# Decoder block on one core: the values product alternates the two sequences, the x2 transpose changes bank, and VectorE copies half of the product

**Profile.** The page is one execution under the profiler, slowest core; times in us unless marked ns, Lnnn a source line. Parts: engine busy times, 40 slices in busy tenths (PEclk is TensorE's granted clock), DMA queues, the critical chain, the costliest instruction groups (busy, mean ns, idle before and its releaser), DMA issues.

```text
span 325.8 us, 10523 instructions
## 1 busy us (share of the span) xinstructions
PE 295.7 (91%) x3918; PEld 242.2 (74%) x3918; DVE 244.7 (75%) x676; ACT 196.9 (60%) x420; POOL 108.7 (33%) x179
## 2 busy tenths in 40 slices
PE   7899899999999999999999999999999888978660
PEld 6767787787778778877887788768886678867540
DVE  0676496969696969697878787878787897477675
ACT  1656475656565656575656565656556837697830
POOL 4013313332343243424341434152515041144253
PEclk9799999999999999999999999999999999999995
DMA  7440075000100010001000100010000002413111
GB/s 217 117 119 18 0 178 160 18 2 18 35 17 0 16 32 16 0 16 32 16 0 16 32 16 0 16 32 16 10 6 16 2 0 82 183 68 121 51 42 48
DMA packets 20215, 14.55 MB, mean 45 GB/s; under 512 B 4768, under 2 KB 18208, under 8 KB 20192
## 3 DMA queue, kind: packets, MB, share of 16 engines
q1 hardware_dynamic: 19648, 13.77, 14.1%
q10 hardware_dynamic: 416, 0.29, 0.3%
q0 software_dynamic: 128, 0.20, 0.3%
HBM read 9.51 MB, written 1.06 MB: 32 GB/s over the span
## 4 chain that ended last, share of the span: by engine, by line
PE 70%; DVE 10%; issue 7%; ACT 4%; POOL 3%; DMA 2%; POOLq 2%; DVEq 1%; SPq 0%; ACTq 0%
PE SC L1071 8%; PE TR L1248 8%; PE AV L1028 8%; PE AV L1225 7%; PE AV L1029 6%; PE AV L1030 6%; PE G L1098 4%; PE G L1036 4%; DVE s L693 3%; PE TR L1283 3%; PE TR L1036 3%; DMA w<-in_WqT 2%; PE G L1109 1%; POOL x L595 1%; PE G L1028 1%
## 5 line engine op out<-in xcount | busy, mean ns | idle before, releaser
L577 POOL TENSOR_TENSOR rs<-ve,half 128x1 f32<-128x1 f32 x16 | 8.8, 549 | 116.1 <-DVE ve L849 116.1
L556 POOL TENSOR_TENSOR p<-s,rc 128x512 f32<-128x512 f32 x32 | 33.4, 1043 | 40.5 <-DVE rc L682 40.5
L316 ACT ACTIVATE Y<-AV 128x512 f32<-128x512 f32 x48 | 28.6, 597 | 25.1 <-PE AV L1030 23.6
L1225 PE MATMUL AV<-pt,V 64*64 64x64 f32 x1024 | 30.5, 221 | 3.1 <-issue 3.1
L1071 PE MATMUL SC<-Y,xts 128*64 128x256 f32 x256 | 31.4, 386 | 1.8 <-DVE s L693 1.1
L1248 PE MATMUL TR<-wo,at 128*64 128x128 f32 x512 | 31.5, 276 | 1.5 <-ACT at L407 1.5
L1225 PEld LDWEIGHTS AV<-pt,V 64*64 64x64 f32 x1024 | 28.5, 135 | 5.5 <-issue 4.4
L1248 PEld LDWEIGHTS TR<-wo,at 128*64 128x64 f32 x512 | 27.6, 137 | 4.3 <-ACT at L407 3.3
L1028 PE MATMUL AV<-xhi,mhi 128*128 128x256 f32 x96 | 30.3, 316 | 0.0
L320 ACT ACTIVATE V<-AV 128x512 f32<-128x512 f32 x32 | 19.1, 596 | 18.1 <-PE AV L1030 17.5
L1029 PE MATMUL AV<-xlo,mhi 128*128 128x256 f32 x96 | 27.2, 283 | 0.0
(11 more groups left out here) (172 smaller groups left out, 746.1 us busy)
## 6 DMA issues: line engine op xcount, KB each, us to landing
wsel<-w SPq DMA_DIRECT2D x14, 257.0 KB, 2.3
ctxt<-in_ctxT SPq DMA_DIRECT2D x8, 128.0 KB, 2.3
xk<-in_x SPq DMA_DIRECT2D x8, 128.0 KB, 2.1
w<-in_W SPq DMA_DIRECT2D x1, 1024.0 KB, 5.8
wsel<-in_W2T SPq DMA_DIRECT2D x1, 1024.0 KB, 5.8
out_x<-x SPq DMA_DIRECT2D x16, 64.0 KB, 1.5
xt_in<-in_xTr SPq DMA_DIRECT2D x7, 128.0 KB, 2.6
xts<-in_xT SPq DMA_DIRECT2D x7, 128.0 KB, 2.2
```

What stands on the lines that cost most here:

```text
L316: A(Y[:, :, u, :], y_bank(u).rearrange("p (a t) -> p a t", a=2), ACT.Copy).then_inc(s["y_sb"], 1)
L556: pl.tensor_tensor(p1[:, js, :, :].rearrange("p j b k -> p (j b) k"), s1[:, js, :, :].rearrange("p j b k -> p (j b) k"), rc1[:, js, :].rea ...
L1225: last = mm(AV[par * S:(par + 1) * S, b, j * S:(j + 1) * S], V[rows, c, h * HD:(h + 1) * HD], pt1[rows, j, par * S:(par + 1) * S], start=T ...
```

**Old kernel.**

- median of 3 runs: 328.44 us (327.83 to 329.89)
- profiled execution: time: 327.61 us
- profiled execution: span of the instructions: 325.8 us
- mean granted TensorE clock: 0.983 of full speed
- busy: TensorE, its weight loads, VectorE, ScalarE, GpSimd: 91%, 74%, 75%, 60%, 33%
- chain that ended last, share by TensorE, VectorE, ScalarE: 70%, 10%, 4%

**Computes.**

```python
x = layernorm(x + self_attention(x))           # 16 heads of 64, relative position bias, softmax over 64 keys
x = layernorm(x + local_cross_attention(x, ctx)) # 16 heads of 8, windows of 32, causal, mask
# one expert of 8 per sequence, picked from the last token's routing logits
h = gelu(x @ W1[sel] + b1[sel])
x = layernorm(x + x + 0.3 * ((h @ W2[sel] + b2[sel]) @ Wo + bo))
```

**Patch.** The values product loops over heads outside and over the two sequences inside, so neighbouring matmuls read different halves of the input rows; both banks of AV are complete at its end. ScalarE copies bank 0 of AV to `at`, VectorE bank 1, placed between its second bias add of tile t+1 and the `padding` operation; the product with Wo waits for both. In the odd steps of the loop (and in step 1) the x2 transpose is written to the second bank of G instead of AV, and the values product there no longer waits for its copy. The cross-attention scores (line 1283 before) take the row groups inside and the sequences outside.

```diff
@@ ScalarE, step
                 if not isinstance(t, int) or t >= 2:
-                    x2t_out(t - 2, AV[:, 0, :])
+                    x2t_out(t - 2, G[:, 1, :] if odd and fill else AV[:, 0, :])
...
-                for b in range(2):
-                    act.wait_ge(s["av_ps"], 2 * t + b + 1)
-                    A(at[:, :, b, :], AV[:, b, :].rearrange("p (j q) -> p j q", j=J), ACT.Copy
-                      ).then_inc(s["at_sb"], 1)
+                act.wait_ge(s["av_ps"], 2 * t + 1)
+                A(at[:, :, 0, :], AV[:, 0, :].rearrange("p (j q) -> p j q", j=J), ACT.Copy).then_inc(s["at0_sb"], 1)
@@ VectorE, step
                     bias1(t + 1, 1)
                 if nxt and not fill:
                     route_logits(0, G[:, 1, :])
+                dve.wait_ge(s["av_ps"], 2 * t + 2)
+                v.tensor_copy(at[:, :, 1, :], AV[:, 1, :].rearrange("p (j q) -> p j q", j=J)).then_inc(s["at1_sb"], 1)
                 if prev:
                     padding(t - 1)
@@ TensorE, step
-            def x2_transpose(t):
+            def x2_transpose(t, bank):
                 pe.wait_ge(s["x2_ok"], t + 1)
-                nc.tensor.transpose(AV[:, 0, 0:P], x2s[:, :], ident[:, :]).then_inc(s["x2t_ps"], 1)
+                nc.tensor.transpose(bank[:, 0:P], x2s[:, :], ident[:, :]).then_inc(s["x2t_ps"], 1)
...
                     elif odd:
-                        pe.wait_ge(s["y_sb"], 8 * (q + 1) + 7)
+                        pe.wait_ge(s["vbd_ok"], 2 * (t + 1))
                     else:
                         pe.wait_ge(s["v_sb"], 4 * q + 3)
-                    x2_transpose(t - 2)
+                    x2_transpose(t - 2, G[:, 1, :] if odd and fill else AV[:, 0, :])
...
                 pe.wait_ge(s["v_sb"], 4 * (q + 1))
-                need(pe, s["x2t_sb"], t - 1)
+                if odd and fill:
+                    pe.wait_ge(s["y_sb"], 8 * (q + 2))
+                else:
+                    need(pe, s["x2t_sb"], t - 1)
...
-                for b in range(2):
-                    rows = slice(b * S, (b + 1) * S)
-                    for j in range(J):
-                        if b == 0 and j % 4 == 0:
-                            pe.wait_ge(s["pt1_sb"], 2 * t + j // 4 + 1)
-                            apart(pe, s["wait_apart"])
-                        for par in range(2):
-                            h = 2 * j + par
+                for j in range(J):
+                    if j % 4 == 0:
+                        pe.wait_ge(s["pt1_sb"], 2 * t + j // 4 + 1)
+                        apart(pe, s["wait_apart"])
+                    for par in range(2):
+                        h = 2 * j + par
+                        for b in range(2):
+                            rows = slice(b * S, (b + 1) * S)
                             last = mm(AV[par * S:(par + 1) * S, b, j * S:(j + 1) * S],
                                       V[rows, c, h * HD:(h + 1) * HD], pt1[rows, j, par * S:(par + 1) * S],
                                       start=True, stop=True)
-                    last.then_inc(s["av_ps"], 1)
+                            if j == J - 1 and par == 1:
+                                last.then_inc(s["av_ps"], 1)
...
                             pe.wait_ge(s["vbd_ok"], 2 * (t + 1))
+                            if odd and fill:
+                                need(pe, s["x2t_sb"], t - 1)
                     transposes(G, s2_block, free2, s["pt2_ps"])
-                pe.wait_ge(s["at_sb"], 2 * (t + 1))
+                pe.wait_ge(s["at0_sb"], t + 1)
+                pe.wait_ge(s["at1_sb"], t + 1)
...
-                for g in range(RG):
...
-                    dims = slice(g * 32, (g + 1) * 32)
-                    for b in range(2):
-                        last = mm((TR, SC)[g // 2][b * S:(b + 1) * S, g % 2, 0:RG * S], qs[dims, b * S:(b + 1) * S],
-                                  kbd[dims, b, :, :].rearrange("p j k -> p (j k)"), start=True, stop=True)
-                    if g % 2 == 1:
-                        last.then_inc(s["s2_ps"], 1)
+                for gg in range(2):
...
+                    apart(pe, s["wait_apart"])
                     for b in range(2):
+                        for g in (2 * gg, 2 * gg + 1):
+                            dims = slice(g * 32, (g + 1) * 32)
+                            last = mm((TR, SC)[gg][b * S:(b + 1) * S, g % 2, 0:RG * S], qs[dims, b * S:(b + 1) * S],
+                                      kbd[dims, b, :, :].rearrange("p j k -> p (j k)"), start=True, stop=True)
+                    last.then_inc(s["s2_ps"], 1)
```

More of the change, by code:

```diff
@@ L196, in build @@
             xt_ld xk_ld ctx_ld xhi_ok xlo_ok xts_ld y_ps y_sb v_ps v_sb kt_ps kt_sb vx_ps vbd_ok kbd_ok
-            s1_ps s1_in s1_mx s1_sub s1_exp s1_sum s1_rc p1_ok pt1_ps pt1_sb av_ps at_sb wo_ps
+            s1_ps s1_in s1_mx s1_sub s1_exp s1_sum s1_rc p1_ok pt1_ps pt1_sb av_ps at0_sb at1_sb wo_ps
             z1_ok st1_ok mv1_ok ve1_ok rs1_ok x1_ok x1b_ok x1t_ps x1t_sb q_ps q_ok
@@ L1273, in step @@
                 pe.wait_ge(s["kbd_ok"], 2 * (t + 1))
-                for g in range(RG):
-                    if g == 2 and nxt:
+                for gg in range(2):
+                    if gg == 1 and nxt:
                         pe.wait_ge(s["s1_in"], 2 * t + 4)
-                    elif g == 2:
+                    elif gg == 1:
                         pe.wait_ge(s["lg_sb"], 2)
-                    if g % 2 == 0:
-                        apart(pe, s["wait_apart"])
-                    dims = slice(g * 32, (g + 1) * 32)
+                    apart(pe, s["wait_apart"])
                     for b in range(2):
-                        last = mm((TR, SC)[g // 2][b * S:(b + 1) * S, g % 2, 0:RG * S], qs[dims, b * S:(b + 1) * S],
-                                  kbd[dims, b, :, :].rearrange("p j k -> p (j k)"), start=True, stop=True)
-                    if g % 2 == 1:
-                        last.then_inc(s["s2_ps"], 1)
+                        for g in (2 * gg, 2 * gg + 1):
[3 more added lines that the diff above has]
+                    last.then_inc(s["s2_ps"], 1)
                 if fill and not odd:
```

**Effect.** The kernel now needs 1.5% more time.

| | before | after |
|---|---|---|
| median, timed again together | 328.13 us (4 runs) | 333.48 us (4 runs, 332.18 to 334.51) |
| ratio | | 1.0148, 95% interval 1.0099 to 1.0197 |
| profiled execution: time, span | 327.61, 325.8 us | 332.62, 330.8 us |
| mean granted TensorE clock | 0.983 | 0.969 |
| busy share TensorE, VectorE, ScalarE | 91%, 75%, 60% | 88%, 77%, 57% |

A forecast was written before the change was run, and what follows sets the result against it. The prediction took TensorE as the engine that ends last almost everywhere in a step. From 328.4 us it took off 1.4 us for seven pairs of steps and 1.0 us for the scores, giving 326.0 us, range 320.0 to 332.5.

The forecast's parts named there:

- The values product: Values product on TensorE: alternating input-row halves makes neighbouring products overlap, from 1.91 us to about 1.0 us.
- The odd step: Odd step: the 0.51 us wait before the values product goes too; about 0.7 us of gain is left.
- The even step: Even step: VectorE's copy delays the next tile's exponential; the values product's gain is lost and 0.5 us more.
- The scores: Cross-attention scores, reordered: may give 0.06 us in each of 16 steps, 1.0 us in all.
- The sum: Whole kernel: 328.4 us less 2.4 us, from pairs of steps and reordered scores, gives 326.0 us.
- the pairs: Even and odd step together: a pair gains 0.2 us, seven pairs 1.4 us.
- The strongest way to slower: Values product stays at 1.9 us, VectorE's copy waits for it; pair loses 0.9 us, 335 us; slower by over 1%: 0.24.

**Why the prediction was wrong.**

**The main cause.** The kernel became slower (5.35 us by the medians, 5.0 us by the spans of the profiled executions) because the copy put on VectorE opens a gap of about 1.3 us on TensorE in each even step. In three of these steps the clock falls behind the gap, which makes about 4.2 us together: steps 10, 12 and 14 took 18.42, 18.23 and 19.79 us, and with the gap filled by spare products, all else as changed, 17.02, 17.02 and 18.16 us. Over 10 runs the kernel so filled took 1.003 of the kernel before, the change as made 1.015. The delay itself nearly cancels against the odd steps: +0.83 us and -0.72 us in the middle of the loop.

**The values product.** I expected the alternation of the sequences to bring it from 1.91 to about 1.0 us. It took 1.16 us: the mechanism was right, the size a little off. The Trainium skill, "TensorEngine Tiling (Array Packing)", section "Tiling Modes", says that different tiles of the array can load weights and multiply in parallel; this trace agrees, with the 1.16 us, for neighbours on different halves of the rows. Neighbours that differ only in the half of the columns are different tiles too, and took 1.91 us.

**The odd step.** The prediction gave it a gain of 0.7 us, because x2's copy no longer holds the bank and ScalarE's later work doesn't stand behind the delayed exponential. It measured 0.72 us (15.18 instead of 15.90 us). The rows bear the reasons out: the 0.51 us wait ahead of the values product is gone, the transposes behind it now wait 0.20 us for the second exponential, and VectorE's residual add starts 2.30 us behind the start of the product with Wo instead of 2.01 us. With the copy back on ScalarE the odd step keeps 0.4 us, so the split copy is worth about 0.3 us there. How the 0.4 us divide between the alternation and the new bank of the x2 transpose was not tried.

**The even step.** I named the right chain: VectorE's copy delays the maxima and subtractions, these the exponential, and ScalarE empties the transposed probabilities only after it. But I put its price at 0.5 us; it was 0.83 us. VectorE waits for the end of the values product and starts the copy at 159.46 us, not at 159.28 us, where its bias add ended before the change, and the copy takes 0.69 instead of 0.65 us. And the forecast let only 0.5 of its 0.65 us reach TensorE, while all of the 0.86 us by which the exponential starts later did. With ScalarE copying both halves the even step took 16.18 us, as before the change (16.19 us), and the kernel 326.55 us, 0.991 of the kernel before, so the copy alone is the cost. With the copy left on VectorE and only ScalarE's order turned round, so that it empties the transposed probabilities ahead of the exponential, the even step took 15.52 us and the kernel 320.69 us, 0.974 of the kernel before.

**The scores.** I added 1.0 us of gain for the reordered cross-attention scores. VectorE's wait for these scores, ahead of its first mask add, was 0.44 or 0.45 us in every step of the loop before the change and after it: the reordering gave nothing.

**The clock: the step of the sum that failed.** The sum priced the even step's lost time at full clock only. It had the gap in it, as "the product starts later", and didn't ask what idle time does to TensorE. The granted clock was full in every stretch of the loop before; behind the gaps of steps 10, 12 and 14 it stood near half (0.50 to 0.61 in stretches of two microseconds), 1.2 instead of 2.4 GHz, for between 3 and 4 us each. The Trainium skill, "TensorE: Matmul & The Clock Gate", section "HAM oscillation — how this bites in real kernels", describes waits between bursts of products that bring the clock down each time; this trace agrees in kind, but here waits of only 1.28 to 1.48 us did it, and not each time. That the tighter values product did it is ruled out: in the loop of the profiled executions no clock fell with the same product, when the gap was filled, when ScalarE's order was turned round, or when ScalarE made both copies. Why gaps of 1.27 to 1.30 us left the clock full in steps 4, 6 and 8 stays open.

In numbers, where the query of step 15 is ready: the changed kernel is 4.97 us behind. Of these the clock falls are 4.2 us; the seven pairs of steps without them add 1.0 us, and the first two steps take off 0.25 us. Forecast had been -2.4 us in all: -1.4 us for the pairs, -1.0 us for the scores, and nothing for the clock.

**The strongest way to slower** that I named, a values product that stays at 1.9 us, didn't happen; its time of 335 us was near the measured 333.48 us for another reason, by luck.

**What to carry to other kernels.**

Splitting the emptying of a result between two engines pays only if what stands behind the copy on each of them can wait: follow the delayed operation through the next engine's program order, and turn that order round where a ready copy stands behind a late operand (here worth 4% of the time against the change as made). The Trainium skill, "TensorEngine Tiling (Array Packing)", section "PSUM Bottleneck", advises using both engines for this; here that cost 0.83 us in an even step in one order and, in the other, the even step gained 0.67 us. And price new idle time on TensorE twice: by its length, and by what the following products take at the lower clock, which can be more (1.2 to 1.6 us in each of three steps here) than the gap cost by itself (0.83 us).

**What the runs showed of the hardware.**

Gaps of 1.28, 1.28 and 1.48 us in otherwise dense work were followed by a fall of TensorE's granted clock from full to half, and with the gaps filled it did not fall there. Three gaps of 1.27 to 1.30 us before 190 us were not followed by one. Idle time of 1.11 us was followed by a fall where ScalarE made both copies, and by none at the same place in the kernel before. Products of 64 by 64 by 64 that alternate between two halves of the rows and two halves of the columns took 1.16 us for 64 records, 18 ns a record, against 30 ns where neighbours share their rows.
